# An eight-sequence two-layer kernel: masks of the expert stage dealt out over a 21-slot table, the threshold found in two parts, one step moved to GpSimd

## The chip, the cores and the metric

The kernel runs on one core of a Trainium2 chip. Its engines are TensorE (PE, with its weight loads as PEld), VectorE (DVE), ScalarE (ACT), GpSimd (POOL) and SyncE (SP, which issues DMAs here). The metric is the device time of one execution in microseconds (us).

## The reference

Eight sequences of 512 tokens with 128 channels pass six residual blocks: a routed feed-forward, causal attention, the same feed-forward, a product-key expert layer, a latent attention, and the same expert layer again. The expert layer is the one that the change is about, and it runs twice (`peer_a`, `peer_b`). For each token and each of 8 heads it scores 64 + 64 keys, takes the 16 best of each half, then the 16 best of their sums, and mixes the experts chosen by a softmax:

```
scores_a = einsum('bthd,hsd->bths', h, keys_a)
scores_b = einsum('bthd,hsd->bths', h, keys_b)
top_a_s, top_a_i = top_k(scores_a, 16)
top_b_s, top_b_i = top_k(scores_b, 16)
prod_s = top_a_s[..., :, None] + top_b_s[..., None, :]
top_scores, top_pos = top_k(prod_s.reshape(B, T, H, 256), 16)
top_weights = softmax(top_scores)
weighted_v = einsum('bthk,bthkd->bthd', top_weights, expert_v[top_expert_idx])
merged = (sigmoid(h @ u_shared) * weighted_v).reshape(B, T, 128)
proj = merged @ W_out.T
out = (proj - mean) * rsqrt(var + 1e-5) * ln_w + ln_b      # x = x + 0.5 * out
```

## The kernel before

The expert stage gathers nothing. For a head, all 4096 experts are scored against all 512 tokens, in 32 chunks of 128 experts: the score minus a threshold (`offset`, which lies between the 16th and the 17th best sum of a token), exponentiated, set to zero where it is negative, and multiplied into the expert vectors.

**Slots.** A sequence is 128 slots, a stage 1024 of them after a lead-in in which only the first sequence's selection runs. A slot is two heads of one chunk, 1024 columns. In it PE makes the sums (`sums`, line 1717) in one of three pairs of banks (`DEPTH`), ACT exponentiates them into one of eight buffers (`exponential`, line 1856, `RING`), and an engine named by `masker(p)` sets the negative ones to zero:

- D: DVE multiplies by (sum >= 0) in one instruction (line 1621), and frees the banks.
- P: GpSimd makes a mask from the exponential and multiplies (lines 1680 and 1683); the banks are free after the exponential.
- A: ACT makes a very steep ReLU of the negated sums (`below`, line 1877), PE subtracts it from the sums with two matmuls (`lower`, line 1725), and ACT's exponential follows one slot later.

Six slots later PE multiplies two slots' weights into the mix (`mix`, line 1740). Who masks is a text: `MASKERS_BUSY` of 16 letters in slots 23 to 111, `MASKERS` of 8 elsewhere, `MASKERS_LAST` in a stage's last sequence.

**What runs beside the slots.** Each engine's program is written out slot by slot. With sequence n's slots run the selection for sequence n + 1 and the end of sequence n - 1. The selection takes four tiles of 128 tokens, started 21 slots apart from slot 23 (`FIRST_TILE`, `PER_TILE`). In a tile DVE does runs of eight small instructions: best eight, take them out, next eight, for each half of the 16 lists (steps 1, 3, 5 and 10, 12, 14), and the same on the candidate sums (`HEADS_AT`). GpSimd makes the candidate sums (line 1666). In slot 113 DVE finds the threshold from them in 12 instructions (`find_offset`); in slots 115, 118, 121 and 124 PE turns the operand with the threshold in it and DVE copies it out (`TURN_SPLIT`, line 1648). The next sequence's first sums wait for the last copy. At the front (slots 0 to 24) stand the next selection's projections, ACT copies of `split`, and the ended sequence's projection, whose norm, scale, shift and addition to x DVE does.

**Other places.** `load` issues all loads on SP, those needed first and then 18 for later, and ends when those needed first have landed. Each expert stage begins with a block of its own in which GpSimd clears `split`. The latent stage's GpSimd clears nine regions right behind its first norm.

## Time and profile before

| | |
|---|---|
| three runs | 5125.04 us median (5117.19 to 5135.63) |
| the profiled execution | 5132.56 us, span 5130.8 us |
| first expert stage, first to last exponential | 1494.8 to 2927.9 us |
| second expert stage, first to last exponential | 3670.8 to 5105.2 us |
| busy over the span | PE 86%, DVE 69%, ACT 68%, POOL 47% |

The two expert stages take more than half of the span, and each repeats the same slots, so the trace is read there: first by stretches of one sequence, then by who waits for whom in them. The shares over the whole span mean little, as other stages have other limits. An engine's busy time is the union of its instructions; ACT and DVE start an instruction about 0.1 us before the one ahead has ended, so an instruction's duration is a little more than it adds.

### The profile page before, as it was taken

The page shows a single profiled execution, that of the slowest core. Times are in us where ns is not written, and L with a number is a line of the kernel's source. Part 1 is how long each engine was busy: PE and PEld are TensorE (multiplying, and loading weights), DVE is VectorE, ACT ScalarE, POOL GpSimd, SP SyncE. Part 2 cuts the span into 40 slices and gives each one's busy share as a digit, 9 for nine tenths or more (in the row PEclk, how much of TensorE's full clock was granted, in tenths as well). Part 3 has the DMA queues.
Part 4 walks back from the last instruction along what each step waited for, and adds up shares of the span by engine and source line. Part 5 has one row for each costly group of instructions (what it writes and reads, how often), then busy time and mean ns, then how long its engine had stood idle before and what let it go on. Part 6 is the DMA issues. An engine that isn't in the chain of part 4 may idle for free. (4 is left out here: it accounts for less than half of the span.)

```text
span 5130.8 us, 76846 instructions
## 1 busy us (share of the span) xinstructions
PE 4404.1 (86%) x25196; PEld 1630.1 (32%) x25464; DVE 3525.4 (69%) x12262; ACT 3475.5 (68%) x5306; POOL 2403.5 (47%) x1624
## 2 busy tenths in 40 slices
PE   6889999998858888888888789998588888888887
PEld 4534444444512222222222144444122222222221
DVE  5756666666767777777778844443677777777787
ACT  2356666663238888888888723333388888888887
POOL 1144455541218657756856500000186567558554
PEclk9989999999969999999999979898699999999999
DMA  1000000000000000000000000000000000000000
GB/s 52 5 1 1 1 1 1 1 1 9 1 1 1 1 1 1 1 1 1 1 1 1 1 9 9 9 6 4 1 1 1 1 1 1 1 1 1 1 1 17
DMA packets 21115, 19.37 MB, mean 4 GB/s; under 512 B 8496, under 2 KB 16752, under 8 KB 20720
## 3 DMA queue, kind: packets, MB, share of 16 engines
q1 hardware_dynamic: 19568, 13.65, 1.1%
q8 instruction: 207, 3.39, 0.3%
q14 instruction: 188, 1.54, 0.1%
q10 hardware_dynamic: 1152, 0.79, 0.1%
HBM read 8.14 MB, written 2.10 MB: 2 GB/s over the span
## 5 line engine op out<-in xcount | busy, mean ns | idle before, releaser
L1856 ACT ACTIVATE peer_b_weight<-psum 128x1024 f32<-128x1024 f32 x1024 | 994.8, 1034 | 204.2 <-PE psum L1717 200.4
L1856 ACT ACTIVATE peer_a_weight<-psum 128x1024 f32<-128x1024 f32 x1024 | 994.8, 1035 | 203.0 <-PE psum L1717 199.3
L1621 DVE SCALAR_TENSOR_TENSOR peer_b_weight<-psum,peer_b_weight 128x1024 f32<-128x1024 f32 x595 | 714.2, 1219 | 298.5 <-ACT peer_b_weight L1856 296.0
L1621 DVE SCALAR_TENSOR_TENSOR peer_a_weight<-psum,peer_a_weight 128x1024 f32<-128x1024 f32 x595 | 714.2, 1219 | 297.4 <-ACT peer_a_weight L1856 294.6
L1717 PE MATMUL psum<-peer_b_split_t,table 128*128 128x512 bf16 x1915 | 556.3, 384 | 80.0 <-DVE peer_b_weight L1621 45.1
L1717 PE MATMUL psum<-peer_a_split_t,table 128*128 128x512 bf16 x1915 | 555.8, 384 | 80.0 <-DVE peer_a_weight L1621 44.7
L1740 PE MATMUL psum<-peer_b_weight,w_expert 128*32 128x512 f32 x4096 | 549.3, 609 | 11.7 <-ACT peer_b_mixed L1867 11.7
L1740 PE MATMUL psum<-peer_a_weight,w_expert 128*32 128x512 f32 x4096 | 548.8, 608 | 11.7 <-ACT peer_a_mixed L1867 11.7
L1680 POOL TENSOR_SCALAR peer_b_mask<-peer_b_weight 128x1024 bf16<-128x1024 f32 x170 | 473.4, 2785 | 181.2 <-ACT peer_b_weight L1856 171.7
L1680 POOL TENSOR_SCALAR peer_a_mask<-peer_a_weight 128x1024 bf16<-128x1024 f32 x170 | 473.4, 2785 | 179.4 <-ACT peer_a_weight L1856 170.5
L681 DVE CUSTOM_DVE_ANT_0 psum<-psum,w_causal_wide 128x128 f32<-128x128 f32 (+3 forms) x512 | 252.8, 494 | 318.0 <-PE psum L843 317.5
L1242 ACT ACTIVATE lat_probs_t<-psum 128x256 f32<-128x256 f32 (+3 forms) x512 | 196.1, 438 | 370.1 <-PE psum L1171 370.1
L1074 DVE TENSOR_REDUCE w_att_Wo<-psum 128x2 f32<-128x256 f32 (+3 forms) x256 | 199.4, 821 | 339.1 <-PE psum L1152 337.9
L913 ACT ACTIVATE att_probs<-psum,att_neg_max 128x128 f32<-128x128 f32 (+3 forms) x512 | 270.9, 529 | 235.0 <-DVE att_neg_max L681 229.2
L1683 POOL TENSOR_TENSOR peer_b_weight<-peer_b_weight,peer_b_mask 128x1024 f32<-128x1024 f32 x170 | 363.3, 2137 | 14.2
L1683 POOL TENSOR_TENSOR peer_a_weight<-peer_a_weight,peer_a_mask 128x1024 f32<-128x1024 f32 x170 | 363.3, 2137 | 14.1
L1717 PEld LDWEIGHTS psum<-peer_b_split_t,table 128*128 128x128 bf16 x2048 | 155.9, 98 | 600.9 <-DVE peer_b_weight L1621 223.0
L1717 PEld LDWEIGHTS psum<-peer_a_split_t,table 128*128 128x128 bf16 x2048 | 156.1, 98 | 599.7 <-DVE peer_a_weight L1621 221.7
L1877 ACT ACTIVATE peer_a_below<-psum 128x1024 bf16<-128x1024 f32 x259 | 266.6, 1029 | 30.3 <-PE psum L1717 29.3
L1877 ACT ACTIVATE peer_b_below<-psum 128x1024 bf16<-128x1024 f32 x259 | 266.6, 1029 | 30.3 <-PE psum L1717 29.3
L843 PE MATMUL psum<-att_query_key_t 64*128 64x128 f32 (+3 forms) x1024 | 215.5, 494 | 41.5 <-ACT att_query_key_t L894 41.4
L662 DVE TENSOR_SCALAR att_probs<-att_probs,att_inverse 128x128 f32<-128x128 f32 (+3 forms) x512 | 236.1, 461 | 21.7
(392 smaller groups left out, 7019.2 us busy)
## 6 DMA issues: line engine op xcount, KB each, us to landing
lat_key_strips<-lat_all_key_t SPq DMA_DIRECT2D x128, 16.0 KB
out<-x_all SPq DMA_DIRECT2D x1, 2048.0 KB, 8.7
w_K<-in_K ACTq DMA_DIRECT2D x1, 512.0 KB, 9.6
w_V<-in_V SPq DMA_DIRECT2D x1, 512.0 KB, 4.6
w_att_Wq<-in_att_Wq SPq DMA_DIRECT2D x1, 512.0 KB, 4.5
w_att_Wk<-in_att_Wk SPq DMA_DIRECT2D x1, 512.0 KB, 5.3
w_att_Wv<-in_att_Wv SPq DMA_DIRECT2D x1, 512.0 KB, 6.2
w_att_Wo<-in_att_Wo SPq DMA_DIRECT2D x1, 512.0 KB, 6.8
```

The source lines that it names most:

```text
L662: nc.vector.tensor_scalar(row, row, inverse[:, k], None, ALU.mult).then_inc(probs_ready, 1)
L681: nc.vector.tensor_tensor_reduce(scores, scores, w["causal_wide"][:, SEQ - width(s):SEQ], -1.0, -MASKED, ALU.add, ALU.min, neg_max[:, s % ...
L843: nc.tensor.matmul(banks[SCORES[(s + k) % DEPTH]][:, 0:width(s)], query_key_t[half, pair % 2, 0, i * P:(i + 1) * P], query_key_t[half, pai ...
L913: nc.scalar.activation(probs[:, s % RING, 0:width(s)], banks[SCORES[s % DEPTH]][:, 0:width(s)], ACT.Exp, bias=neg_max[:, s % RING:s % RING ...
L1074: nc.vector.reduce_max(shift[:, quad % 2, i, 2 * ROWS * pair:2 * ROWS * (pair + 1):ROWS], psum[:, 2 * pair:2 * pair + 2, 0:(i + 1) * P], AX_X,
L1621: nc.vector.scalar_tensor_tensor(e, pair_banks(p), 0.0, e, ALU.is_ge, ALU.mult).then_inc(dve_weight, 1)
L1680: nc.gpsimd.tensor_scalar(mask[:], e, 1.0, None, ALU.is_ge).then_inc(pool_mask, 1)
L1683: nc.gpsimd.tensor_tensor(e, e, mask[:], ALU.mult).then_inc(pool_weight, 1)
L1717: last = nc.tensor.matmul(pair_banks(p)[:, k, :], w["table"][:, h + k, c, :], split_t[:, p // SLOTS % 2, h + k, :], start=True, stop=True)
L1740: last = nc.tensor.matmul(banks[MIX_BANK][32 * k:32 * (k + 1), :], w["expert"][:, c, :], weight[:, p % RING, k % 2, :], start=(c == 0), st ...
L1856: nc.scalar.activation(weight[:, p % RING, :, :], pair_banks(p), ACT.Exp).then_inc(ready, 1)
L1877: nc.scalar.activation(below[:, nth % 2, :, :], pair_banks(p), ACT.Relu, scale=-STEEP).then_inc(below_ready, 1)
```

## The change

- **Masks.** In slots 23 to 111 the 16-letter text gives way to a 21-letter one that starts anew with each tile, and slots 0 to 15 get a text of their own (`MASKERS_FRONT`, in every sequence). By letters, in each of sequences 0 to 6: D 69 to 77, A 37 to 27, P 22 to 24; in the last one D 112 to 111, P 16 to 17. A letters by stretch: slots 0 to 22 six to two, 23 to 85 nineteen to fifteen, 86 to 111 eight to six, 112 to 127 four as before. P letters in 23 to 111: 22 to 21.
- **Selection.** The three runs on candidate sums are at steps 28, 32 and 37 of a tile, not 28, 29 and 30. `top` has two copies.
- **Threshold.** `find_offset` is done once for tiles 0 to 2 and once for tile 3, each in four steps of three or two instructions, in slots 103 to 106 and 113 to 116. The turns are in slots 107, 110, 113 and 119. The next norm moves from slots 116 and 120 to 121 and 125.
- **End of a sequence.** Scale, shift and addition to x go from DVE to GpSimd; the factor 0.5 is put into `ln_w` and `ln_b` once, on ACT.
- **Elsewhere.** The three copies of `split` on ACT stand in slots 11, 18 and 21, not all in 19. `split` is cleared by GpSimd after the first norm, not in a block ahead. The latent stage's clearing waits until the norm is applied. The 18 later loads are issued in the first feed-forward's block.

```diff
-MASKERS_BUSY = "PADAPDADPADDPDAD"
+MASKERS_FRONT = "DPDDDDDPDDDDPDDD"
+MASKERS_TILE = "DDPDADPDADDPAADPDADPD"
...
+                pool.wait_ge(xn_ready, 1)
                 for lane in range(2):
                     nc.gpsimd.memset(key_strips[:, lane, :, :], 1.0).then_inc(filled, 1)
...
-        top = sb("top", [P, LISTS, TOPK])
+        top = sb("top", [P, 2, LISTS, TOPK])
...
-        PART_0, REST_0, PART_1, REST_1, COPIES = 9, 11, 14, 17, 19
-        FIRST_TILE, PER_TILE, TILE_STEPS, HALF_AT = 23, 21, 32, (0, 9)
-        CANDIDATES, HEADS_AT, LAST_HEADS_AT = 16, (28, 29, 30), (23, 24, 26)
+        PART_0, REST_0, PART_1, REST_1, COPIES = 9, 11, 14, 17, (11, 18, 21)
+        FIRST_TILE, PER_TILE, TILE_STEPS, HALF_AT = 23, 21, 38, (0, 9)
+        CANDIDATES, HEADS_AT, LAST_HEADS_AT = 16, (28, 32, 37), (23, 24, 26)
...
-        OFFSET = LAST_TILE_END + 1
-        TURN_SPLIT = [OFFSET + 2 + 3 * t for t in range(TILES)]
-        MOMENTS, NORM = 116, 120
+        OFFSET = (FIRST_TILE + 2 * PER_TILE + HEADS_AT[2] + 1, LAST_TILE_END + 1)
+        TURN_SPLIT = [OFFSET[0] + 4 + 3 * t for t in range(TILES - 1)] + [OFFSET[1] + 6]
+        MOMENTS, NORM = TURN_SPLIT[3] + 2, 125
...
-            pattern = MASKERS_LAST if seq == SEQS - 1 else MASKERS_BUSY if busy else MASKERS
+            if busy and seq < SEQS - 1:
+                return MASKERS_TILE[(at - FIRST_TILE) % PER_TILE]
+            if at < len(MASKERS_FRONT):
+                pattern = MASKERS_FRONT
+            else:
+                pattern = MASKERS_LAST if seq == SEQS - 1 else MASKERS
...
-                            if nth and half == 0:
-                                dve.wait_ge(cand_ready, nth)
+                            if nth >= 2 and half == 0:
+                                dve.wait_ge(cand_ready, nth - 1)
...
+                norm.gpsimd(nc, pool, 1)
+                pool.wait_ge(xn_ready, 1)
+                nc.gpsimd.memset(split[:], 0.0).then_inc(split_filled, 1)
...
+                    if b is not None and s == SCALE:
+                        pool.wait_ge(norm_used, b + 1)
+                        nc.gpsimd.tensor_tensor(
+                            proj, proj, w["ln_w"].unsqueeze(1).broadcast_to([P, TILES, DIM]),
+                            ALU.mult).then_inc(out_step, 1)
+                    if b is not None and s == SHIFT:
...
+                    if b is not None and s == ADD:
+                        pool.wait_ge(out_step, 2 * b + 2)
+                        x = x_all[:, b * TILES:(b + 1) * TILES, :]
+                        nc.gpsimd.tensor_tensor(x, x, proj, ALU.add).then_inc(added, 1)
...
-                                pe.wait_ge(offset_ready, a + 1)
+                            if t in (0, TILES - 1):
+                                pe.wait_ge(offset_ready, 2 * a + (1 if t == 0 else 2))
...
-            for target, source in later:
-                sp.dma_start(target, source).then_inc(loaded_later, 16)
             sp.wait_ge(loaded, 16 * (len(loads) + 1))
```

DVE in a tile of an ordinary sequence, before: `weight` is the mask of a D slot, the others are the runs (x8) of the selection on `top`, `rest`, `cand` and `best`.

```order
L1621 SCALAR_TENSOR_TENSOR peer_a_weight<-psum,peer_a_weight 128x1024 x4
L1488 MAX peer_a_top<-psum 128x8 x8
L1493 MATCH_REPLACE peer_a_rest<-peer_a_top,psum 128x64 x8
L1621 SCALAR_TENSOR_TENSOR peer_a_weight<-psum,peer_a_weight 128x1024
L1502 MAX peer_a_top<-peer_a_rest 128x8 x8
L1621 SCALAR_TENSOR_TENSOR peer_a_weight<-psum,peer_a_weight 128x1024
L1508 TENSOR_TENSOR peer_a_edge<-peer_a_cand 128x8
L1510 COPY peer_a_best<-peer_a_cand 128x8
L1512 MAX peer_a_best<-peer_a_cand 128x8 x8
L1516 MATCH_REPLACE w_K<-peer_a_best,peer_a_cand 128x49 x8
L1621 SCALAR_TENSOR_TENSOR peer_a_weight<-psum,peer_a_weight 128x1024
L1524 MAX peer_a_best<-w_K 128x8 x8
```

The same place after the change:

```order
L1619 SCALAR_TENSOR_TENSOR peer_a_weight<-psum,peer_a_weight 128x1024 x4
L1496 MAX peer_a_top<-psum 128x8 x8
L1619 SCALAR_TENSOR_TENSOR peer_a_weight<-psum,peer_a_weight 128x1024
L1501 MATCH_REPLACE peer_a_rest<-peer_a_top,psum 128x64 x8
L1619 SCALAR_TENSOR_TENSOR peer_a_weight<-psum,peer_a_weight 128x1024
L1510 MAX peer_a_top<-peer_a_rest 128x8 x8
L1619 SCALAR_TENSOR_TENSOR peer_a_weight<-psum,peer_a_weight 128x1024
L1516 TENSOR_TENSOR peer_a_edge<-peer_a_cand 128x8
L1518 COPY peer_a_best<-peer_a_cand 128x8
L1520 MAX peer_a_best<-peer_a_cand 128x8 x8
L1619 SCALAR_TENSOR_TENSOR peer_a_weight<-psum,peer_a_weight 128x1024 x2
L1496 MAX peer_a_top<-psum 128x8 x8
```

The first three runs of the next half no longer follow the candidate runs, which now stand one by one among the masks, and every run but one has a mask on each side.

DVE at the end of an ordinary sequence, before: the last part of `find_offset`, then the first turn's copy (`split_t`).

```order
L1540 SCALAR_TENSOR_TENSOR peer_a_scale<-peer_a_scale,peer_a_best 128x32
L1544 SCALAR_TENSOR_TENSOR peer_a_scale<-peer_a_inside,peer_a_scale 128x32
L1547 SCALAR_TENSOR_TENSOR peer_a_offset<-peer_a_offset,peer_a_scale 128x32
L1550 SCALAR_TENSOR_TENSOR peer_a_offset<-peer_a_offset,peer_a_limit 128x32
L1553 CAST peer_a_split<-peer_a_offset 128x32
L1555 TENSOR_TENSOR peer_a_offset_rest<-peer_a_offset,peer_a_split 128x32
L1558 CAST peer_a_split<-peer_a_offset_rest 128x32
L1560 TENSOR_TENSOR peer_a_split<-peer_a_offset_rest,peer_a_split 128x32
L1621 SCALAR_TENSOR_TENSOR peer_a_weight<-psum,peer_a_weight 128x1024 x2
L1648 COPY peer_a_split_t<-psum 128x8x128
```

After the change, the second part of it (8 columns, tile 3), up to the last turn's copy:

```order
L1551 SCALAR_TENSOR_TENSOR peer_a_scale<-peer_a_scale,peer_a_best 128x8
L1554 SCALAR_TENSOR_TENSOR peer_a_scale<-peer_a_inside,peer_a_scale 128x8
L1557 SCALAR_TENSOR_TENSOR peer_a_offset<-peer_a_offset,peer_a_scale 128x8
L1619 SCALAR_TENSOR_TENSOR peer_a_weight<-psum,peer_a_weight 128x1024
L1561 SCALAR_TENSOR_TENSOR peer_a_offset<-peer_a_offset,peer_a_limit 128x8
L1564 CAST peer_a_split<-peer_a_offset 128x8
L1566 TENSOR_TENSOR peer_a_offset_rest<-peer_a_offset,peer_a_split 128x8
L1619 SCALAR_TENSOR_TENSOR peer_a_weight<-psum,peer_a_weight 128x1024
L1570 CAST peer_a_split<-peer_a_offset_rest 128x8
L1572 TENSOR_TENSOR peer_a_split<-peer_a_offset_rest,peer_a_split 128x8
L1619 SCALAR_TENSOR_TENSOR peer_a_weight<-psum,peer_a_weight 128x1024 x2
L1647 COPY peer_a_split_t<-psum 128x8x128
```

Masks now stand between the steps, and two more after the last; a part on 24 columns for the other three tiles stands some 30 rows earlier.

GpSimd at the front of an ordinary sequence, after the change (`mask` and `weight` are the two instructions of a P slot):

```order
L1681 TENSOR_SCALAR peer_a_mask<-peer_a_weight 128x1024
L1684 TENSOR_TENSOR peer_a_weight<-peer_a_weight,peer_a_mask 128x1024
L1707 TENSOR_TENSOR peer_a_xn<-peer_a_h_tok,peer_a_split 128x512
L1681 TENSOR_SCALAR peer_a_mask<-peer_a_weight 128x1024
L1684 TENSOR_TENSOR peer_a_weight<-peer_a_weight,peer_a_mask 128x1024
L1711 TENSOR_TENSOR peer_a_split<-peer_a_xn,peer_a_split 128x32x16
L142 TENSOR_TENSOR peer_a_out_rstd<-peer_a_out_var_eps,minus_half 128x4
L1689 TENSOR_TENSOR peer_a_mixed<-peer_a_mixed,w_ln_w 128x512
L1694 TENSOR_TENSOR peer_a_mixed<-peer_a_mixed,w_ln_b 128x512
L1700 TENSOR_TENSOR x_all<-x_all,peer_a_mixed 128x512
L1681 TENSOR_SCALAR peer_a_mask<-peer_a_weight 128x1024
```

Before, there are no `mask` rows between the last norm and these, and the three rows on `mixed` and `x_all` are DVE's.

## Rows read from the trace of the kernel before

**Rows 1.** By stretch of a sequence: us; busy PE, PEld, DVE, ACT, POOL; clock, DMA.

```profile
2042.60:2077.10 34.50, 30.81 (x188) 10.72 (x190) 24.13 (x35) 32.15 (x42) 3.32 (x3) 1.00 0.00 0
2077.10:2107.50 30.40, 25.78 (x142) 6.60 (x140) 22.05 (x81) 25.76 (x28) 24.15 (x12) 1.00 0.00 1
2107.50:2138.50 31.00, 27.73 (x150) 6.80 (x151) 22.93 (x108) 26.80 (x30) 29.10 (x24) 1.00 0.00 1
2138.50:2167.30 28.80, 25.70 (x143) 6.95 (x144) 22.95 (x110) 26.84 (x30) 27.36 (x17) 1.00 0.00 1
2167.30:2202.20 34.90, 30.52 (x171) 7.07 (x172) 26.34 (x130) 31.34 (x34) 32.44 (x22) 1.00 0.00 1
2202.20:2226.60 24.40, 21.21 (x134) 6.23 (x136) 22.56 (x56) 18.86 (x20) 3.13 (x2) 0.93 0.00 1
2042.60:2226.60 184.00, 161.75 (x915) 44.37 (x932) 140.97 (x517) 161.75 (x178) 119.50 (x76) 0.99 0.00 1
2776.30:2928.90 152.60, 133.17 (x775) 28.38 (x790) 136.87 (x137) 127.50 (x132) 80.09 (x33) 1.00 0.00 1
```

**Rows 2.** Waits of ACT in that sequence: us in total, times, longest us.

```profile
ACT peer_a_weight L1856 <- PE psum L1717: 16.1, 27, 2.3
```

**Rows 3.** Instructions by line, first expert stage: busy us, mean ns | idle before.

```profile
L1877 ACT ACTIVATE peer_a_below<-psum 128x1024 bf16<-128x1024 f32 x259 | 266.6, 1029 | 30.3 <-PE psum L1717 29.3
L1725 PE MATMUL psum<-peer_a_below,w_minus_ident_bf 128*128 128x512 bf16 x517 | 156.0, 383 | 70.8 <-ACT peer_a_below L1877 67.1
L1621 DVE SCALAR_TENSOR_TENSOR peer_a_weight<-psum,peer_a_weight 128x1024 f32<-128x1024 f32 x595 | 714.2, 1219 | 297.4 <-ACT peer_a_weight L1856 294.6
L1680 POOL TENSOR_SCALAR peer_a_mask<-peer_a_weight 128x1024 bf16<-128x1024 f32 x170 | 473.4, 2785 | 179.4 <-ACT peer_a_weight L1856 170.5 <-POOL peer_a_weight L1683 9.0
L1683 POOL TENSOR_TENSOR peer_a_weight<-peer_a_weight,peer_a_mask 128x1024 f32<-128x1024 f32 x170 | 363.3, 2137 | 14.1
L1666 POOL TENSOR_TENSOR peer_a_cand<-peer_a_top 128x64 f32<-128x64 f32 (+5 forms) x224 | 58.6, 294 | 44.8 <-DVE peer_a_top L1502 44.8
L1692 POOL TENSOR_TENSOR peer_a_xn<-peer_a_h_tok,peer_a_split 128x512 f32<-128x512 f32 x8 | 9.2, 1156 | 189.1 <-ACT peer_a_split L1913 189.1
L1508 DVE TENSOR_TENSOR peer_a_edge<-peer_a_cand 128x8 f32<-128x8 f32 x32 | 11.2, 349 | 1.9 <-POOL peer_a_cand L1666 1.9
```

**Rows 4.** Timeline of the joint: start, us, instruction [idle before]; ACT, then DVE.

```profile
2204.72 2.85 ACT L1856 ACTIVATE peer_a_weight<-psum 128x1024 f32<-128x1024 f32 x3 [0.63 <-PE psum L1717]
2209.90 1.02 ACT L1856 ACTIVATE peer_a_weight<-psum 128x1024 f32<-128x1024 f32 x1 [2.33 <-PE psum L1717]
...
2206.09 0.21 DVE L1531 TENSOR_TENSOR peer_a_offset<-peer_a_best 128x32 f32<-128x32 f32 x1
...
2208.43 0.30 DVE L1560 TENSOR_TENSOR peer_a_split<-peer_a_offset_rest,peer_a_split 128x32 bf16<-128x32 f32 x1
...
2210.82 0.68 DVE L1648 COPY peer_a_split_t<-psum 128x1024 bf16<-128x1024 bf16 x1
```

**Rows 5.** Line 1508: min/median/max ns, first and last start.

```profile
L1508 DVE TENSOR_TENSOR peer_a_edge<-peer_a_cand x32: 153/169/766, 1442.7 to 2751.1; 128x8 f32<-128x8 f32 x32
```

**Rows 6.** Timeline of the start; landing time of one load, last column.

```profile
10.86 1.63 SPq L2004 DMA_DIRECT2D w_shares<-in_shares  x1
...
24.47 1.28 ACT L488 ACT_TABLE_LOAD   x1 [24.47 <-PEq L1998]
...
w_shares<-in_shares SPq DMA_DIRECT2D x1, 1.5 KB, 4.9
```

**Rows 7.** Timeline where stages begin and end; a wait of DVE in the lead-in.

```profile
1408.54 3.51 POOL L1469 MEMSET peer_a_split<- 128x4096 bf16 x1 [14.30 <-POOLq L2082]
...
2940.83 0.69 DVE L1579 TENSOR_TENSOR peer_a_mixed<-peer_a_mixed,w_ln_w 128x512 f32<-128x512 f32 x1
...
2946.74 8.51 DVE L129 TENSOR_SCALAR lat_xn<-x_all,lat_mean_var,lat_rstd 128x128 f32<-128x128 f32 x4 [1.12 <-POOL lat_rstd L141]
...
DVE peer_a_top L1488 <- POOL peer_a_cand L1666: 6.0, 3, 2.0
```

More of the change, by code:

```diff
@@ L245, in sequences, with _ @@
             with nc.Block() as block:
+                @block.sync
+                def _(sp):
+                    for target, source in later:
+                        sp.dma_start(target, source).then_inc(loaded_later, 16)
                 @block.vector
@@ L1355, in peer_stage @@
         copies_ready = stage.sem("copies_ready")
+        split_filled = stage.sem("split_filled")
         scores_ready = stage.sem("scores_ready")
@@ L1379, in peer_stage @@
         norm_used = stage.sem("norm_used")
+        out_step = stage.sem("out_step")
         proj_ready = stage.sem("proj_ready")
@@ L1463, in tokens @@
             return x_all[:, of * TILES + t, :]
-        with nc.Block() as block:
-            @block.gpsimd
-            def _(pool):
-                nc.gpsimd.memset(split[:], 0.0)
         with nc.Block() as block:
@@ L1493, in find_tile @@
                                 last = nc.vector.match_replace(
-                                    rest[:, first + n, :], top[:, first + n, 0:8],
+                                    rest[:, first + n, :], top[:, nth % 2, first + n, 0:8],
                                     scores[:, n * KEYS:(n + 1) * KEYS], MASKED)
@@ L1501, in find_tile @@
                             for n in lists:
-                                nc.vector.max(top[:, first + n, 8:16],
+                                nc.vector.max(top[:, nth % 2, first + n, 8:16],
                                               rest[:, first + n, :]).then_inc(top_ready, 1)
@@ L1574, in project @@
                                        b + 1).then_inc(norm_used, 1)
-                    for at, op, vec in ((SCALE, ALU.mult, w["ln_w"]), (SHIFT, ALU.add, w["ln_b"])):
-                        if s == at:
-                            chain.wait()
-                            dve.wait_ge(norm_used, b + 1)
-                            chain.did(nc.vector.tensor_tensor(
-                                proj, proj, vec.unsqueeze(1).broadcast_to([P, TILES, DIM]), op))
-                    if s == ADD:
-                        chain.wait()
-                        for t in range(TILES):
-                            x = tokens(b, t)
-                            last = nc.vector.scalar_tensor_tensor(x, proj[:, t, :], 0.5, x,
-                                                                  ALU.mult, ALU.add)
-                            if t < TILES - 1:
-                                chain.did(last)
-                        last.then_inc(added, 1)
                 def back(of, g):
@@ L1642, in _ @@
                         find_tile(a, t, at)
-                    if s == OFFSET:
-                        find_offset(a)
+                    for part in range(2):
+                        if 0 <= s - OFFSET[part] < 4:
+                            find_offset(a, part, s - OFFSET[part])
                     for t in range(TILES):
@@ L2053, in _ @@
             nc.scalar.activation(w["att_Wq"], w["att_Wq"], ACT.Copy, scale=HEAD_DIM ** -0.5)
+            nc.scalar.activation(w["ln_w"], w["ln_w"], ACT.Copy, scale=0.5)
+            nc.scalar.activation(w["ln_b"], w["ln_b"], ACT.Copy, scale=0.5)
             keep(1, w["dq_uq_t"], banks[4][:, 0:DIM])
```

108 lines of the change are left out of this document (59 added, 49 removed).

## The prediction

> **What bounds the kernel now.** I read the stretches of one ordinary sequence first, then the waits in it, then the groups by line. Sequence 3 of the first expert stage is cut at slots 0, 23, 44, 65, 86 and 112; the seventh row is its sum, the eighth a stage's last sequence [rows 1]. The reader is to see that ACT is busy in 161.75 of 184.0 us and idle in 22.3, by stretch in 2.4, 4.6, 4.2, 2.0, 3.6 and 5.5. Most of the idle time, 16.1 us, is put down to PE's sums [rows 2]. PE is busy for 161.75 us too, but it works in order and is three slots ahead at most, so part of its share is waiting for others' masks. GpSimd has 95% of the stretch from 2138.5 (27.36 of 28.8), DVE 92% of the one from 2202.2 (22.56 of 24.4). So ACT is first, PE close behind, and each of the other two is near its limit in a stretch of its own. There are 14 such sequences; sequence 3 stands for all of them. In the last sequence of a stage ACT masks nothing, and DVE is busy in 136.87 of 152.6 us.
>
> **Ten A masks fewer a sequence.** On ACT a mask is one instruction of 1.03 us [rows 3]. It starts before the one ahead ends: three exponentials together take 2.85 us [rows 4], a pitch of (2.85 - 1.03) / 2 = 0.91. A mask thus adds 0.91 to 1.03; I take 1.0, so 10 us a sequence. On PE it is 156.0 us for 259 masks, 0.60 each [rows 3]. What takes their place is 8 D masks of 1.22 us, about 1.15 with the overlap (1.20 of union each, 714.2 / 595), and 2 P masks of 2.79 + 2.14 and some 0.2 of gaps, 5.1 us [rows 3]. That is paid by stretch:
>
> Slots 0 to 22, 34.5 us. ACT loses four masks: 32.15 - 4.0 = 28.15. PE 30.81 - 4 x 0.60 = 28.4. DVE gets one mask more and loses scale, shift and addition. GpSimd, 3.32 before, gets three P masks (15.3) and three operations on 128x512 at 1.16 each [rows 3], together 22 of some 32 us, so these are covered; the scale step waits for DVE's norm, and behind the three on GpSimd nothing is due before the P mask of slot 25, which they may delay by a microsecond; PE asks for that one seven slots later. With ACT idle 3.6, as PE and ACT come close to each other, this gives 31.8, or -2.7. The bounds are -4.5 (idle falls to 1.9) and -1.5.
>
> Slots 23 to 85, 90.2 us. ACT is busy in 79.4, less four masks 75.4. GpSimd has 15 P masks and three sets of candidate sums (58.6 / 32 = 1.83 a tile [rows 3]): 76.5 + 5.5 = 82, a floor that the stretch cannot go far below. DVE is 67.9 + 5 x 1.15 = 73.7, PE 79.2 - 2.4 = 76.8. ACT was idle for 10.8 here. With a P or A letter behind each of DVE's runs, a D mask that a run would hold up is rarer, so I take 9: 84.4, or -5.8, at which GpSimd has 97% and PE 91%. The bounds are -8 (GpSimd's floor) and -3 (idle grows by one).
>
> Slots 86 to 111, 34.9 us. ACT falls to 29.3, but DVE is what ends last now: 26.34, two D masks (2.3), the first part of the threshold, two turn copies of 0.68 [rows 4]. The whole of `find_offset` lasted from 2206.09 to 2208.73 [rows 4], 2.6 us for 12 short instructions; 24 columns for 32 hardly change that. And it now runs beside P masks. Of that the nearest row is line 1508, a small operation on two tensors that stands in a tile: 0.17 median, 0.77 at most [rows 5], 0.35 in the mean [rows 3]. So I put 0.19 on each of the 12, 2.3 us; the bounds are nothing and 0.6 each, 7 us. The sum is 26.3 + 2.3 + 2.6 + 1.4 + 2.3 = 34.9. PE waits in slot 107 for the step behind slot 106's mask, one slot back, a microsecond more: 36.0, or +1.1. Bounds -1.5 and +6.
>
> Slots 112 to 127, 24.4 us. Here stands the stall that the change cuts up: `find_offset` holds the next D mask back, ACT waits 2.33 us for PE [rows 4], and the granted clock is 0.93 in the mean of this stretch, where the other rows show 1.00 [rows 1]. It returns as four steps with masks between; PE waits in slot 119 for a step of slot 116, three slots back, which costs it nothing as far as it leads. Tile 3's part still has 12 instructions, so only two copies leave: DVE 22.56 - 1.4 = 21.2. ACT's work of 18.86 stays; its idle time falls from 5.5 to 3.1, and 22.0 is left, -2.4. Bounds -4 and -1. Late next is DVE itself, with 96% of that.
>
> The four give -2.7 - 5.8 + 1.1 - 2.4 = -9.8 a sequence, 14 times: -137 us.
>
> A rule of the Trainium skill speaks against the +1.1. A DVE operation with two inputs in SBUF and a GpSimd one that reads SBUF use a shared port that is given away whole: the second waits until the first has ended (page "SBUF — State Buffer", section "Who interferes with whom"). The row agrees that there is a wait, as its longest case is 0.6 us above the median [rows 5]; by the rule a wait could be as long as a GpSimd mask instruction, which line 1508 does not show. With the longest that the row shows on each of the 12, the sum above would be 4.9 higher.
>
> **Elsewhere.** Last sequences: one D mask and DVE's 2.3 us of scale, shift and addition go, out of a stretch where DVE is the bound: -2.5 each, -5.
>
> Start: the first stage begins at 24.47, when SP has issued everything; the last load needed is issued from 10.86 to 12.49 and its landing is 4.9 us [rows 6]. From 15.8 or 17.4 with half a microsecond to end the block: -8, bounds -6.5 and -11.5 (issue alone). The 18 later issues then lie beside a feed-forward that does not use them.
>
> Expert stages: the clearing of 3.51 us and its block's end go from the chain [rows 7], -3.9 each; it now lies beside ACT's and PE's first steps, and only `split`'s first copy waits for it. In the lead-in DVE waits three times for candidate sums, 6.0 us [rows 7]; with two copies of `top` it does not. Three of the four turns move ahead of the last candidates, for which DVE waits anyway. I take -7 each, bounds -3 and -10. Together -22.
>
> Latent stage: four instructions of DVE take 8.51 us beside GpSimd's clearing [rows 7]; one instruction over as many columns takes 0.69 where GpSimd is idle [rows 7], and for four short ones I take 1.1, so -7.4. The strips' loads wait for the first three clearings, which then end well ahead of the keys.
>
> End of a stage: GpSimd's three steps (3 x 1.16) instead of DVE's 0.69 [rows 7] and two like it: +1.2 each, +2.4. Two more ACT copies ahead of the attention add less than one.
>
> Together -8 - 22 - 7.4 + 2.4 = -35. With the sequences -137 - 5 - 35 = -177. The profiled execution took 5132.6 us, which is 7.5 above the median of the runs; taken off the median, 5125 - 177 = 4948.
>
> **Rivals.**
> PE keeps its share. If PE's order and not ACT's work sets the pace, a sequence only loses what PE loses: (161.75 - 6.0) / 0.879 = 177.2, so -6.8. For it: ACT's waits are all on PE's sums [rows 2], and the last sequence, without A masks, also has PE at 87%. Against it: ACT has 93% in the stretch from 2138.5, where PE has 89%. 14 x -6.8 - 40 = -135: 4990.
>
> The stalls go altogether. If the letters behind the runs and the threefold lead take ACT's idle time from 22 to 17 us, a sequence falls to 151.75 + 17 = 168.8, -15: 14 x -15 - 40 = -250, 4875. For it: the idle time is regular and not spread; against it: GpSimd's 82 in slots 23 to 85, and DVE's 34.9 in the next stretch.
>
> The threshold is blocked by GpSimd. If each of the 12 instructions in slots 103 to 106 waits for a whole GpSimd multiplication of 2.14 us [rows 3], the last tile grows by 25.7 - 2.3 more, a sequence by 13.6, and 14 x 13.6 - 40 makes 5275: slower. It decides from 1.25 us an instruction on, where 12 x 1.06 makes up for -9.8 and the 40 elsewhere. For it: a wait of 0.6 is there [rows 5], and P letters stand in slots 101, 105 and 109. Against it: the mean is 0.35, and the steps are short, so several of them pass while GpSimd changes instructions. This is what the rule of the Trainium skill's page "SBUF — State Buffer" would come to at its worst.
>
> The masks are dealt out and nothing moves, as what is saved on ACT comes back as idle time: only the -35 to -40 elsewhere remain, 5087.
>
> **How the numbers follow.** The forecast has 0.52, with a range of its own from 4915 to 4980. PE's share 0.22, the stalls gone 0.17, ACT's time given back 0.05, the threshold blocked 0.04. About 0.3%, or 15 us, is what a measurement here can tell from no change. All cases but the blocked threshold are beyond it on the fast side; a weaker form of that one would end within it. So 0.93 faster, 0.03 the same, 0.04 slower. The range of 8 in 10 leaves out the outer half of the stalls gone and what is slower than PE's share by more than its bounds: 4880 to 5030.
>
> **What will show it.** ACT's below instructions fall from 259 to 189 a stage. An ordinary sequence is near 174 us, with slots 23 to 85 at 82 to 87, 86 to 111 not shorter than 33, and 112 to 127 near 22. The clock stays 1.00 behind slot 112. The small operations of the threshold's first part show a mean near 0.4 us and a spread, those of the second part near 0.2. The first feed-forward starts near 16.5 us, and the latent norm's four instructions take 1.1 us. The forecast is wrong if ACT is idle for more than 27 us in a sequence, or if DVE's or PE's waits in slots 103 to 112 exceed 5 us.

## The result: 0.5% faster, where 3.5% was forecast

The changed kernel takes 5099.58 us (median of 7 runs, 5097.08 to 5122.99), the kernel before 5125.7 in the same comparison (7 runs). The ratio is 0.9953 [0.9932, 0.9974]: 26 us faster, where 177 were forecast. The profiled executions are 5132.6 and 5122.99, 10 us apart; the changed kernel's lies 23 us above its own median, so the sums below are made between the two traces.

Sequence 3 of the first expert stage, cut at the same slots as [rows 1]; the seventh row is the whole sequence, the last a stage's last one. Columns: us; busy PE, PEld, DVE, ACT, POOL; clock, DMA, GB/s.

```profile
2033.50:2066.40 32.90, 29.15 (x180) 9.83 (x182) 25.25 (x35) 28.87 (x38) 18.03 (x9) 1.00 0.00 1
2066.40:2094.80 28.40, 26.32 (x145) 6.37 (x145) 21.20 (x78) 24.89 (x28) 24.89 (x18) 1.00 0.01 1
2094.80:2122.50 27.70, 25.21 (x140) 5.86 (x142) 23.91 (x109) 24.80 (x26) 25.10 (x14) 1.00 0.00 1
2122.50:2153.60 31.10, 26.60 (x149) 6.85 (x142) 24.54 (x112) 25.55 (x28) 27.75 (x24) 1.00 0.00 1
2153.60:2197.20 43.60, 35.48 (x195) 9.01 (x197) 39.22 (x147) 30.81 (x33) 34.92 (x22) 0.88 0.00 1
2197.20:2218.20 21.00, 18.77 (x119) 4.84 (x112) 19.82 (x54) 18.86 (x21) 2.01 (x2) 1.00 0.00 1
2033.50:2218.20 184.70, 161.53 (x913) 42.76 (x912) 153.93 (x531) 153.77 (x168) 132.70 (x83) 0.97 0.00 1
2773.40:2925.80 152.40, 138.22 (x790) 28.80 (x792) 133.75 (x130) 127.31 (x132) 88.28 (x38) 0.98 0.00 1
```

ACT has ten instructions fewer and 8.0 us less work (10 were forecast), and the sequence is 0.7 us longer. Four of the six stretches gained 10.3 us together; slots 65 to 85 lost 2.3 of it and slots 86 to 111 lost 8.7, 43.6 us for 34.9. (PE's busy time hardly moved although its weight loads fell from 932 to 912: [rows 1] has 17 matmul records fewer than loads, so the 161.75 there is too small, and part of the work now ran at a lower clock.) In slots 86 to 111 DVE is busy for 39.22, against 26.34 before, and the granted clock is 0.88. The waits in that stretch (us in total, times, longest):

```profile
ACT peer_a_weight L1872 <- PE psum L1732: 12.7, 9, 5.9
PE psum L1861 <- DVE peer_a_split L1572: 3.2, 1, 3.2
PE psum L1732 <- DVE peer_a_weight L1619: 3.1, 2, 2.7
```

So ACT waits for PE's sums, and PE for the threshold's last step and for a DVE mask. DVE waits for ACT's exponentials elsewhere in the stretch, 5.9 us in six waits, but from 2176.9 to 2190.2, where the threshold's first part stands, it is busy for 13.0 of 13.3 us. With what, its timeline shows (start, us, instruction; short MAX8 operations left out), and under it GpSimd's in the same microseconds.

```profile
2179.08 2.02 DVE L1542 TENSOR_TENSOR peer_a_offset<-peer_a_best 128x24 f32<-128x24 f32 x1
...
2182.99 0.61 DVE L1551 SCALAR_TENSOR_TENSOR peer_a_scale<-peer_a_scale,peer_a_best 128x24 f32<-128x24 f32 x1
2183.63 0.18 DVE L1554 SCALAR_TENSOR_TENSOR peer_a_scale<-peer_a_inside,peer_a_scale 128x24 f32<-128x24 f32 x1
...
2184.29 1.06 DVE L1564 CAST peer_a_split<-peer_a_offset 128x24 bf16<-128x24 f32 x1
2185.39 2.15 DVE L1566 TENSOR_TENSOR peer_a_offset_rest<-peer_a_offset,peer_a_split 128x24 f32<-128x24 f32 x1
2187.46 1.21 DVE L1619 SCALAR_TENSOR_TENSOR peer_a_weight<-psum,peer_a_weight 128x1024 f32<-128x1024 f32 x1
```

```profile
2178.91 2.13 POOL L1684 TENSOR_TENSOR peer_a_weight<-peer_a_weight,peer_a_mask 128x1024 f32<-128x1024 f32 x1
2181.01 1.53 POOL L1665 TENSOR_TENSOR peer_a_cand<-peer_a_top 128x128 f32<-128x128 f32 x6
2182.51 2.77 POOL L1681 TENSOR_SCALAR peer_a_mask<-peer_a_weight 128x1024 bf16<-128x1024 f32 x1
2185.36 2.12 POOL L1684 TENSOR_TENSOR peer_a_weight<-peer_a_weight,peer_a_mask 128x1024 f32<-128x1024 f32 x1
```

Line 1542 adds two vectors of 24 columns and takes 2.02 us: it began 0.17 into GpSimd's multiplication and ended 0.06 behind it. Line 1566 began 0.03 into the next one (slot 105's mask) and took 2.15. In the whole trace 14 of the 16 first parts did just the same, each with its twelve instructions at 7.9 us; the other two lie in the lead-ins of the stages, away from the masks. The second part, where GpSimd has no mask, has the same lines at 0.17:

```profile
2200.43 0.17 DVE L1542 TENSOR_TENSOR peer_a_offset<-peer_a_best 128x8 f32<-128x8 f32 x1
...
2204.51 0.17 DVE L1566 TENSOR_TENSOR peer_a_offset_rest<-peer_a_offset,peer_a_split 128x8 f32<-128x8 f32 x1
```

The mask of slot 106 starts at 2187.46 behind line 1566, and PE, which has the turn's transposes next in its order (slot 107), waits 3.2 us for line 1572. Line 1542's delay shows ahead of that: the DVE mask behind it began only at 2181.86, PE waited 2.69 us for it, and ACT's next exponential waits 2.68. The one after, behind the turn, waits 5.93.

### The profile page after: what moved, and what is told of

Its sections match the earlier page's. It is cut to its first block and busy times, and to the rows that moved or that the text cites. A ratio compares the mean times of both kernels' runs of the same rounds, so it can differ in the third digit from the quotient of the medians.

```text
span 5121.0 us, 76596 instructions
## 1 busy us (share of the span) xinstructions
PE 4410.8 (86%) x25184; PEld 1605.8 (31%) x25184; DVE 3708.5 (72%) x12468; ACT 3363.1 (66%) x5168; POOL 2603.0 (51%) x1732
## 5 line engine op out<-in xcount | busy, mean ns | idle before, releaser
L1619 DVE SCALAR_TENSOR_TENSOR peer_a_weight<-psum,peer_a_weight 128x1024 f32<-128x1024 f32 x650 | 778.3, 1218 | 230.4 <-ACT peer_a_weight L1872 228.0
L1619 DVE SCALAR_TENSOR_TENSOR peer_b_weight<-psum,peer_b_weight 128x1024 f32<-128x1024 f32 x650 | 778.3, 1218 | 228.4 <-ACT peer_b_weight L1872 225.9
L1732 PE MATMUL psum<-peer_a_split_t,table 128*128 128x512 bf16 x2048 | 590.4, 389 | 87.3 <-DVE peer_a_weight L1619 67.0
L1732 PE MATMUL psum<-peer_b_split_t,table 128*128 128x512 bf16 x2048 | 589.4, 388 | 88.2 <-DVE peer_b_weight L1619 67.9
L1681 POOL TENSOR_SCALAR peer_a_mask<-peer_a_weight 128x1024 bf16<-128x1024 f32 x185 | 512.2, 2769 | 277.6 <-ACT peer_a_weight L1872 274.2
L1681 POOL TENSOR_SCALAR peer_b_mask<-peer_b_weight 128x1024 bf16<-128x1024 f32 x185 | 512.2, 2769 | 275.5 <-ACT peer_b_weight L1872 272.0
L1684 POOL TENSOR_TENSOR peer_b_weight<-peer_b_weight,peer_b_mask 128x1024 f32<-128x1024 f32 x185 | 395.4, 2137 | 15.5
L1684 POOL TENSOR_TENSOR peer_a_weight<-peer_a_weight,peer_a_mask 128x1024 f32<-128x1024 f32 x185 | 395.3, 2137 | 15.5
L1172 PE MATMUL psum<-w_att_Wv,lat_key_strips 32*128 32x512 f32 (+3 forms) x1024 | 232.6, 535 | 16.4 <-ACT lat_probs_t L1249 16.4
```

Source lines behind the costliest of these rows:

```text
L1172: nc.tensor.matmul(banks[TURNED_SCORES[v % DEPTH]][:, 0:(TILES - j) * P], key_strips[rows, seq % 2, quad % QUADS, j * P:(j + 1) * P], shif ...
L1619: nc.vector.scalar_tensor_tensor(e, pair_banks(p), 0.0, e, ALU.is_ge, ALU.mult).then_inc(dve_weight, 1)
L1681: nc.gpsimd.tensor_scalar(mask[:], e, 1.0, None, ALU.is_ge).then_inc(pool_mask, 1)
L1684: nc.gpsimd.tensor_tensor(e, e, mask[:], ALU.mult).then_inc(pool_weight, 1)
L1732: last = nc.tensor.matmul(pair_banks(p)[:, k, :], w["table"][:, h + k, c, :], split_t[:, p // SLOTS % 2, h + k, :], start=True, stop=True)
```

## The experiments

Means over the 12 ordinary sequences (neither the first nor the last of a stage), in us. A stretch that begins with slot n is cut at the start of the exponential that has n others ahead of it in its sequence:

| kernel | 0–22 | 23–85 | of it 65–85 | 86–111 | 112–127 | sum |
|---|---|---|---|---|---|---|
| before | 34.5 | 90.2 | 28.8 | 34.9 | 24.1 | 183.7 |
| forecast (of sequence 3) | 31.8 | 84.4 | | 36.0 | 22.0 | 174.2 |
| changed | 32.9 | 87.3 | 31.2 | 43.8 | 20.9 | 184.8 |
| turns two slots later | 32.9 | 87.3 | 31.2 | 42.5 | 20.9 | 183.5 |
| 101, 105 by ACT | 32.8 | 87.3 | 31.2 | 37.1 | 21.6 | 178.9 |
| both | 32.8 | 87.3 | 31.2 | 36.1 | 21.9 | 178.1 |
| both, mix copied first | 31.5 | 86.1 | 30.0 | 36.1 | 21.9 | 175.6 |

**Turns two slots later.** PE's turn for the first three tiles moves back by two slots.

```diff
-        TURN_SPLIT = [OFFSET[0] + 4 + 3 * t for t in range(TILES - 1)] + [OFFSET[1] + 6]
+        TURN_SPLIT = [OFFSET[0] + 6 + 3 * t for t in range(TILES - 1)] + [OFFSET[1] + 6]
```

> The first three turns of the operand stand two slots later (109, 112, 115 for 107, 110, 113); all else as in the changed kernel, whose slots 86 to 111 take 43.6 us where 36.0 was forecast. Theory P (PE's place): PE comes to the turn of slot 107 one slot behind the step of slot 106 and holds the next sums back; with three slots between them the stretch falls by some 6 us to 37 or 38, and 14 sequences make some 5015 us. Theory G (GpSimd): what is late is the step itself, since its small DVE operations wait for GpSimd's mask instructions; the turn's place then only hides part of it, the stretch falls by 2 to 3 us to about 41, and the time is near 5065 us. The ACT wait ahead of slot 107 stays at 2.7 us by G and stays too by P; the one ahead of slot 108 (5.9 us) goes by P and becomes one ahead of slot 109 by G.

5097.01 us, 0.9947 [0.9925, 0.9968]; 1.3 us a sequence. That PE's place in the order makes the loss falls. The other theory's sizes, about 41 us and 5065, were missed too. PE's wait goes from the threshold's last step to DVE's masks, which stand behind the same instructions:

```profile
PE psum L1732 <- DVE peer_a_weight L1619: 6.6, 3, 3.5
```

**GpSimd out of slots 101 and 105.** ACT masks these two.

```diff
-                return MASKERS_TILE[(at - FIRST_TILE) % PER_TILE]
+                return "A" if at in (101, 105) else MASKERS_TILE[(at - FIRST_TILE) % PER_TILE]
```

> The turns stay where the change put them, but slots 101 and 105 are masked by ACT and not by GpSimd, so that no GpSimd mask runs beside the four steps of the threshold's first part. It costs ACT two instructions of 1.0 us. Theory G: the 12 small operations take some 2.5 us in sum and not 9, the wait ahead of slot 107 goes, the one ahead of 108 falls to 1 or 2 us, slots 86 to 111 fall by 5 us to about 38.5, time near 5030 us. Theory P: the operations get shorter, but PE still waits in slot 107 for a step one slot back; the stretch falls by 2 us at most, time near 5075 us.

5022.12 us, 0.9797 [0.9772, 0.9822]. The same stretch, and the lines that took 2 us (by line: busy us, mean ns):

```profile
2128.60:2165.60 37.00, 33.27 (x193) 8.46 (x192) 33.24 (x140) 32.47 (x34) 24.42 (x18) 1.00 0.00 1
```

```profile
L1542 DVE TENSOR_TENSOR peer_a_offset<-peer_a_best 128x24 f32<-128x24 f32 x8 | 1.7, 214 | 0.3
L1566 DVE TENSOR_TENSOR peer_a_offset_rest<-peer_a_offset,peer_a_split 128x24 f32<-128x24 f32 x8 | 1.6, 200 | 0.3
```

DVE is busy 6.0 us less, 5.5 of it the twelve instructions (7.9 to 2.4); the clock is 1.00 and the stretch 6.7 shorter by the means. ACT got two masks more and the kernel is faster: of the 8.9 us by which the stretch had grown, the two GpSimd masks made 6.7.

**Both edits.** The two diffs above together.

> Both edits: turns two slots later and no GpSimd masks in slots 101 and 105. Both theories expect the stretch near the 36 us that were forecast. By G the gain over the run with ACT's masks alone is 1 to 2 us a sequence, 5010 us; by P the gain over the run with the later turns alone is 1 us at most. If neither is the cause, the stretch stays above 40.

5015.19 us, 0.978 [0.9759, 0.9801]. Slots 86 to 111 take 36.1. That this is the 36.0 of the forecast is a coincidence: two more masks are ACT's here, and DVE is busy for 32.6, not for the 34.9 of the forecast's sum.

**The threshold whole.** The changed kernel with `find_offset` undivided again, where it was before, its turns behind it (115, 118, 121, 124), moments and norm at 116 and 120.

```diff
-        OFFSET = (FIRST_TILE + 2 * PER_TILE + HEADS_AT[2] + 1, LAST_TILE_END + 1)
+        OFFSET = LAST_TILE_END + 1
...
-                def find_offset(a, part, at):
+                def find_offset(a):
```

> The changed kernel with the threshold and the turns as before (12 operations in slot 113, turns in 115, 118, 121, 124, next norm in 116 and 120): the new masks, the parted runs, the moved last steps and the four changes elsewhere, without the divided threshold. If the divided threshold is what ate the gain (G or P), slots 86 to 111 take 33 to 35 us, 112 to 127 go back to 24.4, a sequence takes 178 and the whole 5005 to 5020 us. If it is the masks themselves that do not pay in the last tile (DVE full), that stretch stays above 38 and the time above 5060.

5052.83 us, 0.9857 [0.9825, 0.9889]; slots 86 to 111 36.5, slots 112 to 127 24.1, a sequence 180.8. That is more than the 33 to 35, 178 and 5005 to 5020 expected if the division had eaten the gain. But the stretch is 7.3 us below the changed kernel's 43.8, although GpSimd masks slots 101 and 105 here too: neither these masks nor the division alone makes the loss, but the two side by side. With the threshold whole the new letters, with the parted runs and the moved last steps, are worth 2.9 us a sequence; dividing it among GpSimd's masks cost 4.0. Divided, with the two masks on ACT and the turns later, the sequence is 2.6 shorter than this (178.1).

**Relief for GpSimd in slots 44 to 85.** On top of both edits, one more GpSimd mask goes to ACT, slot 63 or slot 59.

```diff
-                return "A" if at in (101, 105) else MASKERS_TILE[(at - FIRST_TILE) % PER_TILE]
+                return "A" if at in (63, 101, 105) else MASKERS_TILE[(at - FIRST_TILE) % PER_TILE]
```

> On the kernel with both edits (178.1 us a sequence, slots 44 to 64 27.7 and 65 to 85 31.2), slot 63 is masked by ACT and not by GpSimd. There GpSimd's mask ends 0.1 us ahead of the mix that waits for it, and slot 63 is the last of a group of heads, whose sum ACT must copy out before the next group's first mix. Theory L (a late mask at the group's end): slots 65 to 85 fall by 2.5 to 3 us to near 28.5 and the time by some 35 to 4980 us. Theory W (GpSimd's work in the tile is what counts, wherever the mask stands): the same fall as in the run with slot 59. Rival (the copy and the step back at the group's end cost this themselves): no fall, and ACT's extra 1.0 us shows.

> The same with slot 59 in place of 63, so that GpSimd has as many masks as in the run with slot 63 but the one at the group's end stays with it. W: both stretches together fall as much as there, 2.5 to 3 us, since the mask of slot 63 is no longer begun late. L: they fall by 1 us or less. Rival: no fall.

5025.66 us (0.9797 [0.9778, 0.9816]) and 5016.13 (0.9783 [0.9767, 0.9799]). Slots 44 to 85 take 59.5 and 59.6, against 58.9 without: GpSimd's load isn't what makes slots 65 to 85 longer than before. Neither theory came true; the rival, no fall and ACT's extra mask showing, did.

**Elsewhere only.** The kernel before with the later loads issued inside the feed-forward, and the two clearings moved.

```diff
+                    for target, source in later:
+                        sp.dma_start(target, source).then_inc(loaded_later, 16)
...
+                nc.gpsimd.memset(split[:], 0.0).then_inc(split_filled, 1)
...
+                pool.wait_ge(xn_ready, 1)
```

> The kernel before with three of the changes elsewhere alone: the 18 later loads issued in the first feed-forward, split cleared behind the first norm, the latent stage's clearing behind its norm. The forecast's working gives -8 - 2 x 3.9 - 7.4 = -23 us, so 5101 us, with the first feed-forward's first instruction near 16.5 us, the lead-ins 3.9 us shorter and the latent norm's four instructions at 1.1 us. If other work hides them, within 8 us of the kernel before.

5111.41 us, 0.9963 [0.995, 0.9977]; medians 22 us apart, where 23 were expected.

**Heads together.** Both edits, with the three runs of a tile's head side by side again as before.

```diff
-        CANDIDATES, HEADS_AT, LAST_HEADS_AT = 16, (28, 32, 37), (23, 24, 26)
+        CANDIDATES, HEADS_AT, LAST_HEADS_AT = 16, (28, 29, 30), (23, 24, 26)
```

> On the kernel with both edits, the three runs on candidate sums stand at steps 28, 29 and 30 again, back to back; all else as there (178.1 us a sequence). If parting them pays, as the forecast had it in its smaller idle time, each of slots 44 to 64, 65 to 85 and 86 to 111 grows by 0.5 to 1.5 us, the time by 20 to 60 us to 5035 to 5075. If not, within 10 us of 5015.

5037.11 us, 0.9828 [0.9805, 0.985]; slots 65 to 85 are 1.3 longer, a sequence 1.9. Parting the runs pays; it isn't the cause of the longer stretch.

**The mix copied first.** What remained was PE at the switch from one group of mixes to the next. In the kernel with both edits, at slot 70, ACT and then PE:

```profile
1929.23 1.02 ACT L1893 ACTIVATE peer_a_below<-psum 128x1024 bf16<-128x1024 f32 x1
1931.75 1.94 ACT L1872 ACTIVATE peer_a_weight<-psum 128x1024 f32<-128x1024 f32 x2 [1.49 <-PE psum L1732]
1933.58 0.59 ACT L1883 COPY peer_a_mixed<-psum 128x512 f32<-128x512 f32 x1
```

```profile
1930.11 1.06 PE L1755 MATMUL psum<-peer_a_weight,w_expert 128*32 128x512 f32 x8 [0.91 <-issue]
...
1934.31 1.06 PE L1755 MATMUL psum<-peer_a_weight,w_expert 128*32 128x512 f32 x8 [1.74 <-ACT peer_a_mixed L1883]
```

The last mix of the group ends at 1931.17, while ACT is idle. But ACT's order has the copy behind that slot's exponentials, and PE's next mix waits 1.74 us for it. Per expert stage (us, times, longest), in the kernel before and in the changed one:

```profile
PE psum L1740 <- ACT peer_a_mixed L1867: 11.7, 8, 1.7
```

```profile
PE psum L1755 <- ACT peer_a_mixed L1883: 21.0, 15, 1.7
```

The edit puts the copy ahead of the slot's exponential, once in the kernel with both edits and once in the kernel before.

```diff
                 for p, s, seq, a, b, coming in each_slot():
+                    if group_mixed(p - 1) is not None:
+                        keep_mixed(group_mixed(p - 1))
                     if seq is not None:
...
-                    if group_mixed(p - 1) is not None:
-                        keep_mixed(group_mixed(p - 1))
```

> The kernel with GpSimd's masks out of slots 101 and 105 and the turns two slots later, and besides ACT's copy of a finished mix (a group of 32 slots, at slots 6, 38, 70 and 102) ahead of that slot's exponential instead of behind it. Open is why slots 65 to 85 take 31.2 us where the kernel before took 28.8. Theory S (the switch of the mix sets the pace): PE's first mix of a new group waits for that copy, 21.0 us a stage in 15 waits of up to 1.7, where the kernel before had 11.7 in 8; ACT was idle for 1.49 us just ahead of the copy in slot 70 and could have done it there. These waits fall under 8 us a stage, slots 65 to 85 take 29.5 to 30, an ordinary sequence 175.5 to 176.5 instead of 178.1, and the whole 4970 to 4990. Theory F (PE or the others make it up, the wait is covered): slots 65 to 85 stay at 31.0 to 31.4, an ordinary sequence at 177.8 or more, the whole 5005 to 5025.

> The kernel before with the same edit alone: ACT's copy of a finished mix ahead of the slot's exponential. If the switch's waits are what the new letters added to (theory S), there is less to win here: 11.7 us a stage in 8 waits, at most 1.6 a sequence, so an ordinary sequence takes 182.3 to 183.3 instead of 183.7 and the whole 5105 to 5120. If the copy's place is worth the same with either set of letters, it gains as much here as in the kernel after, 1.5 to 2.5 a sequence, 5090 to 5105, and it doesn't explain the difference in slots 65 to 85. Where ACT is the bound, an exponential that now starts 0.6 us later may cost as much: 5125 or more.

4980.06 us, 0.9708 [0.9692, 0.9725], the best of all kernels here, 120 us below the changed one's median. On the kernel before, 5112.36 us, 0.9967 [0.9956, 0.9977]. With the new letters the copy's place is worth 2.5 us a sequence, and PE has no wait for it left:

```profile
L1755 PE MATMUL psum<-peer_a_weight,w_expert 128*32 128x512 f32 x4096 | 546.0, 605 | 12.4 <-issue 12.4
```

With the old letters it is worth 1.2: 1.8 less in slots 0 to 22, and 0.4 more in slots 23 to 43 and in slots 65 to 85 (29.2). So in slots 65 to 85 the copy's place is worth 1.2 of the 2.4 us by which the changed kernel is longer. With the copy first in both kernels 0.8 is left (30.0 and 29.2), and no run here shows its cause.

**One GpSimd mask at a time.** The last kernel, with GpSimd in one of the two slots again.

```diff
-                return "A" if at in (101, 105) else MASKERS_TILE[(at - FIRST_TILE) % PER_TILE]
+                return "A" if at == 101 else MASKERS_TILE[(at - FIRST_TILE) % PER_TILE]
```

> The kernel with ACT masking slots 101 and 105, the turns two slots later and the mix copied first, but slot 105 masked by GpSimd again as in the changed kernel. In the changed kernel's trace two threshold instructions with two SBUF inputs end with a GpSimd multiplication: line 1542 (2.02 us, the mask of slot 101) and line 1566 (2.14 us, the mask of slot 105); the second stands right ahead of the DVE mask of slot 106. With both masks on ACT slots 86 to 111 take 36.1 us, with both on GpSimd and the turns later 42.5. Theory E (each held instruction costs its own wait): slots 86 to 111 take 38.5 to 40, a sequence 178 to 179.5, the whole 5010 to 5035. Theory T (only the one ahead of slot 106 counts, since the first has masks of slack ahead of it): 41 to 42.5, a sequence 180.5 to 182, the whole 5045 to 5070, and line 1566 keeps an instruction of 1.5 to 2.1 us in each sequence. Theory N (a single one finds cover): under 37, 4980 to 4995.

> The same with slot 101 on GpSimd again and slot 105 on ACT. Theory E: slots 86 to 111 take 38 to 39.5, the whole 5005 to 5030. Theory T: 36 to 37, the whole 4975 to 4995 (then this mask may as well stay on GpSimd), although line 1542 keeps an instruction of some 2 us in each sequence. Theory N: as theory T here.

5004.17 us (0.9737 [0.9719, 0.9754]) with slot 105 on GpSimd, 5006.8 (0.9747 [0.9725, 0.9769]) with slot 101; slots 86 to 111 38.3 and 37.9, just under what a price for each mask of its own led to. That only the mask ahead of slot 106 counts is wrong. Line 1566 took 0.20 with slot 105 on GpSimd: without the delay at slot 101 the steps come earlier, and other lines meet GpSimd's instructions. DVE, then GpSimd:

```profile
2150.80 0.99 DVE L1564 CAST peer_a_split<-peer_a_offset 128x24 bf16<-128x24 f32 x1
2151.82 0.20 DVE L1566 TENSOR_TENSOR peer_a_offset_rest<-peer_a_offset,peer_a_split 128x24 f32<-128x24 f32 x1
...
2153.55 2.22 DVE L1572 TENSOR_TENSOR peer_a_split<-peer_a_offset_rest,peer_a_split 128x24 bf16<-128x24 f32 x1
```

```profile
2150.67 2.77 POOL L1681 TENSOR_SCALAR peer_a_mask<-peer_a_weight 128x1024 bf16<-128x1024 f32 x1 [3.41 <-ACT peer_a_weight L1872]
2153.52 2.13 POOL L1684 TENSOR_TENSOR peer_a_weight<-peer_a_weight,peer_a_mask 128x1024 f32<-128x1024 f32 x1
```

Now it is the last of the twelve that begins 0.03 into the multiplication and takes 2.22. By the traces the twelve take 2.4 us with neither mask on GpSimd, 4.7 with slot 101's, 5.3 with slot 105's and 7.9 with both; slots 86 to 111 take 36.1, 37.9, 38.3 and (turns later, mix not copied first) 42.5. So 2.3, 2.9 and 5.5 us held on DVE cost 1.8, 2.2 and 6.4: the loss follows what is held, and both masks cost more than one and the other. PE's waits for DVE in the stretch grow with it, from 0.6 us in the mean to 2.4, 3.2 and 5.7. PE's granted clock stays 1.00 in all 12 sequences with neither mask and with slot 105's. With both it falls in all 12, to 0.91 in the mean. With slot 101's it falls in four, to 0.96, and there the stretch takes 38.6 us instead of 37.6. How much of the 6.4 the clock makes, no run here separates.

## Why the prediction was wrong, step by step

**The step that failed: the threshold's 12 instructions beside GpSimd, and PE's "microsecond more".** 0.19 was put on each, 2.3 us above the 2.6 that the whole took; together they take 7.9, which is 5.3 above. The direction and even the bound (7) held for DVE alone. What the sum lacked is behind it: PE's turn in slot 107 waits 3.2 us for the last step, and the stretch grew by 8.9, not by 1.1. The size came from the wrong reading of [rows 5]: a longest case of 0.77 was taken as the longest wait. It is what was left of a GpSimd multiplication. The same instance in the kernel before, DVE and GpSimd:

```profile
1963.68 0.77 DVE L1508 TENSOR_TENSOR peer_a_edge<-peer_a_cand 128x8 f32<-128x8 f32 x1
```

```profile
1962.27 2.14 POOL L1683 TENSOR_TENSOR peer_a_weight<-peer_a_weight,peer_a_mask 128x1024 f32<-128x1024 f32 x1
```

It began 1.41 into the multiplication and ended 0.04 behind it, at 1964.45, and all 14 cases above 0.7 in that trace lie just so, since the order repeats every sequence. The row could not show a longer wait because its instruction never came earlier. The other 50 cases began beside a mask comparison or nothing and took 0.15 to 0.42; the 14 above 0.4 began 0.65 into a comparison. Laid against GpSimd's timeline, the row would have shown what held it.

This is the rival of the threshold blocked by GpSimd, given 0.04, in a weaker form: two of the twelve wait for nearly a whole multiplication and one for the end of a comparison, not all twelve. The prediction said that a weaker form would end within 15 us of no change; it ended 26 us on the fast side. In time the rival of ACT's time given back (5087) lies nearest, but not by its mechanism: the time was not spread over the waits, two masks in one stretch took it. The rule that was cited against the step, the Trainium skill's page "SBUF — State Buffer", section "Who interferes with whom" (an operation of DVE with two inputs in SBUF and one of GpSimd that reads SBUF: the second waits for the end of the first), agrees with the trace for the multiplication: 28 of 28 ended 0.05 to 0.06 behind it. For the comparison, which also reads SBUF, it does not: line 1554 ran in 0.18 us inside it, and line 1551 ended 1.68 before it did. The measurement decides, and what the rule is worth hangs on which GpSimd instruction stands there.

**Slots 23 to 85:** -2.9 for -5.8. ACT's work in sequence 3 is 75.2 us, as put down (75.4), but its idle time is 12.0 where 9 were taken and 10.8 had been there: masks behind DVE's runs did not make it smaller. The mix's copy in slot 70, which was not looked at, is worth 1.2; the floor of 82 by GpSimd was never reached.

**Slots 0 to 22:** -1.6 for -2.7. ACT's work is 28.87 for the 28.15 put down, its idle time 4.0 for 3.6. With the copy in slot 6 first the stretch takes 31.5 for the 31.8 forecast, but that is luck: the copy's place is worth 1.8 here with the old letters too, so it isn't what the sum lacked.

**Ten A masks:** 1.0 us each was put down, and ACT's busy time fell by 8.0, 0.8 each, below the bounds of 0.91 to 1.03.

**Slots 112 to 127:** -3.2 for -2.4, within its bounds; the clock is 1.00 there, as said.

**Per sequence:** the four came to +1.1 instead of -9.8. Of the 10.9 between them the two masks on GpSimd make 5.9 by their removal (184.8 to 178.9), the turns' place 0.7 more, the copy's place 2.5; 1.8 is left between 175.6 and the forecast's 173.9 (183.7 - 9.8). As the copy's place gains 1.2 in the kernel before too, it closes that part of the gap without having caused it, and some 3 us are left. The 2.0 us that the ten masks took off ACT less than put down may be a part of them; no run here tests it. The first sequences of the stages, for which sequence 3 had to stand, lost 5.1 each.

**Last sequences:** -2.1 in sum for -5. DVE was not the only bound: its busy time fell by 3.1 [rows 1].

**Elsewhere:** -35 was put down. Between the two traces the first expert stage starts 15.6 us earlier (forecast -18.9), the way from its end to the second's start is 18.0 shorter (-17 with the end of the stage), and the end 2.2 longer: -31. With 12 x 1.1 and 2 x 5.1 for the sequences and -2.1 for the last ones that is -10, the difference of the two traces. The start and the latent norm came as worked out:

```profile
16.45 1.28 ACT L494 ACT_TABLE_LOAD   x1 [16.45 <-PEq L2015]
```

```profile
2945.27 1.12 DVE L130 TENSOR_SCALAR lat_xn<-x_all,lat_mean_var,lat_rstd 128x128 f32<-128x128 f32 x4 [1.13 <-POOL lat_rstd L142]
```

The first was 24.47 [rows 6], forecast 16.5; the second 8.51 [rows 7], forecast 1.1. The run of these parts alone gave 22 us of the 26 that the whole change is worth.

**What was to show it:** the below instructions are 189 a stage, the second part's small operations 0.17, both as forecast; the first part's are 0.66 in the mean (7.9 / 12) where 0.4 was given. Both conditions for the forecast being wrong came true, PE's waits of 5.9 us in slots 103 to 112 (limit 5), ACT's idle time of 30.9 (184.7 - 153.77; limit 27).

## What to carry to other kernels

Before short two-input DVE instructions are put among GpSimd's masks, lay the ones that already run there against GpSimd's timeline: a duration that always ends with a GpSimd instruction is no price but the rest of that instruction, and its worst case is the whole of it. In a kernel that repeats its order, 64 instances show a few phases only, so a median and a maximum bound nothing. Where a step moves into an in-order engine's path, price what waits behind it, and look for the small copies that free a bank: one instruction put into an idle moment was worth 35 us here, and 15 in the kernel before.
